# dstage2 contracted over 128 rows with both experts, loads and stores on two queues, half of x_bd placed by GpSimd

## What was changed

`dn_a` and `t2` now hold a token's two experts one above the other on the partitions (64 rows each), so that `dstage2` makes one product of 128 rows for each token in place of two of 64. `dgather_a` writes that layout, and its eviction, now always on VectorE, multiplies by the probabilities. The eviction of `dstage1` becomes four copies of 64 by 256 elements for each chunk, two on ScalarE and two on VectorE; all of `dgather_b` is evicted by ScalarE. GpSimd places the second expert's part of `x_bd`. `spread` takes the probabilities straight from `prob`. One of the first half's two loads of x is issued from ScalarE's queue; the second half's stores are cut into four, the last of them issued by ScalarE. The list of steps is reordered throughout (its lines that are not shown differ in order only, but for `keep.0.1`, one more matmul on a blank tile).

```diff
@@ -70,23 +70,23 @@
 
 PROGRAM = []
 for _word in """
-norm1.0.0 norm1.0.1 norm1.1.0 setup.0.0 norm1.1.1 xnT.0.0 keep.0.2 qkv.0.0 qkv.0.1 squares.0.0 qkv.0.2 qkv.0.3 squares.0.1 xnT.0.1 rms.0.0 parts.0.0
...
-norm2.0.0 values.1.2 tables.0.6 norm2.0.1 scores.1.6 norm2.0.2 norm2.0.3 values.1.3 scores.1.7 xt.0.0 den.1.2 den.1.3 x_bd.0.0 logits.0.0 dcopy.1.0
-values.1.4 values.1.5 top2.0.0 prob.0.0 sel.1.0 route.0.0 values.1.6 x_bd.0.1 gather_b.0.0 gather_b.0.1 slotp.0.0 values.1.7 back.1.0 ocopy.1.0 oT.1.0
...
-dlogits.1.2 dlogits.1.3 dstage2.0.0 dstage2.0.1 dstage2.0.2 top2.1.1 dstage2.0.3 route.1.1 dgather_b.1.0 dgather_b.1.1 dgather_a.1.0 dgather_b.1.2
-dgather_b.1.3 end.0.0 end.0.1 prob.1.1 dgather_a.1.1 dgather_a.1.2 end.0.2 dgather_a.1.3 end.0.3 spread.1.0 dstage1.1.0 dstage1.1.1 dstage1.1.2
-dstage1.1.3 dstage2.1.0 dstage2.1.1 end.0.4 dstage2.1.2 dstage2.1.3 end.1.0 end.1.1 end.1.2 end.1.3 end.1.4
+norm1.0.0 norm1.0.1 xnT.0.0 norm1.1.0 keep.0.2 setup.0.0 norm1.1.1 qkv.0.0 qkv.0.1 squares.0.0 qkv.0.2 qkv.0.3 squares.0.1 xnT.0.1 qkv.0.4 rms.0.0
...
+norm2.0.1 values.1.1 values.1.2 values.1.3 norm2.0.2 norm2.0.3 values.1.4 den.1.1 scores.1.5 xt.0.0 scores.1.6 scores.1.7 logits.0.0 values.1.5
+den.1.2 top2.0.0 prob.0.0 den.1.3 values.1.6 dcopy.1.0 x_bd.0.0 route.0.0 sel.1.0 gather_b.0.0 values.1.7 ocopy.1.0 gather_b.0.1 back.1.0 oT.1.0
...
+dgather_a.0.3 dlogits.1.1 dlogits.1.2 dlogits.1.3 top2.1.1 dstage2.0.0 prob.1.1 dstage2.0.1 dstage2.0.2 route.1.1 dstage2.0.3 end.0.0 spread.1.0
+dgather_b.1.0 dgather_a.1.0 end.0.1 dgather_b.1.1 dgather_a.1.1 dgather_b.1.2 dgather_b.1.3 dgather_a.1.2 dgather_a.1.3 dstage1.1.0 dstage1.1.1
+dstage1.1.2 dstage1.1.3 dstage2.1.0 dstage2.1.1 end.0.2 dstage2.1.2 dstage2.1.3 end.0.3 end.0.4 end.1.0 end.1.1 end.1.2 end.1.3 end.1.4
 """.split():
     _step, _r, _i = _word.split(".")
     PROGRAM.append((_step, int(_r), int(_i)))
@@ -96,11 +96,9 @@
 def emptiers(step, r, i):
     if step == "route" and i == 0:
         return "D"
-    if r == 0 and step in ("dgather_b", "dgather_a"):
-        return "AD"[i % 2]
     return {"xnT": "A", "qkv": "A", "kT": "D", "qT": "D", "sel": "D", "back": "D", "wo": "D", "xt": "A", "logits": "D", "dlogits": "D", "route": "AD", "slotp": "D",
-            "gather_b": "D", "gather_a": "A", "stage1": "A", "stage2": "A", "spread": "D", "dgather_b": "A", "dgather_a": "A",
-            "dstage1": "D"}.get(step, "")
+            "gather_b": "D", "gather_a": "A", "stage1": "A", "stage2": "A", "spread": "D", "dgather_b": "A", "dgather_a": "D",
+            "dstage1": "AD"}.get(step, "")
 
 
 def fill_emptied_by(step, r, i):
@@ -187,9 +185,8 @@
         tab = [sb(f"tab{i}", [P, 2048], F16) for i in range(2)]
         unscale = sb("unscale", [P, 2])
         tab_scale = sb("tab_scale", [P, 2], I32)
-        cst = sb("cst", [P, 5 * P + G])
+        cst = sb("cst", [P, 4 * P])
         ident, iota = cst[:, 0:P], cst[:, P:2 * P]
-        tau_of, g_of = cst[0:HT, 4 * P:5 * P], cst[0:HT, 5 * P:5 * P + G]
         slot_of = [cst[0:HT, P * k:P * k + P] for k in (2, 3)]
         shift, exp_scale = sb("shift", [P, 1]), sb("exp_scale", [P, 1])
 
@@ -221,8 +218,8 @@
 
         h_cols = [a.rearrange("q (o n) -> q o n", o=D1) for a in (late[3][:, :], early[0][:, 0:2 * N])]
         dn_b = late[1][:, :].rearrange("q (g k b) -> q g k b", g=G, k=2)
-        dn_a = late[2][:, :].rearrange("q (g k a) -> q g k a", g=G, k=2)
-        t2 = late[3][:, :].rearrange("q (g k b) -> q g k b", g=G, k=2)
+        dn_a = late[2][:, :].rearrange("q (n a) -> q n a", n=HT)
+        t2 = late[3][:, :].rearrange("q (n b) -> q n b", n=HT)
         stage = [late[i][:, :] for i in (2, 3)]
         ydn = [sb(f"ydn{r}", [P, TH, C]) for r in range(2)]
         gamma_rows = ydn[1][:, 0:2, :]
@@ -235,8 +232,7 @@
         hot_up = [sb(f"hot_up{r}", [P, 2, 2, G]) for r in range(2)]
         hotA, hotB = [[sb(f"hot{ab}{r}", [P, 2, 2, G], BF16) for r in range(2)] for ab in "AB"]
         slot_prob = sb("slot_prob", [P, 2])
-        prob_cols = sb("prob_cols", [HT, 2, G, 2])
-        prob_dn = sb("prob_dn", [P, 2, G, 2])
+        prob_dn = sb("prob_dn", [P, 2, HT])
 
 
         bn = sb("bn", [P, T, 6])
@@ -264,7 +260,7 @@
         names = ["x_loaded0", "x_loaded1", "zeros_ready",
                  "norm1_ready", "norm1_by_A", "norm1_by_D", "squares_ready", "squares_summed", "scaled_ready", "hi_ready",
                  "scores_filled", "probs_ready", "pv_filled", "den_filled", "den_copied", "heads_ready", "centered", "bias_chain", "biases_split", "ring_filled", "ring_by_A", "ring_by_D",
-                 "norm2_factors", "norm2_by_A", "norm2_by_D", "x_bd_by_A", "x_bd_by_D",
+                 "norm2_factors", "norm2_by_A", "norm2_by_D", "x_bd_by_A", "x_bd_by_P",
                  "gap_ready", "gap_exp", "hot_ready", "prob_ready", "a_turned", "h_cols_by_A", "h_cols_by_D",
                  "dstage2_filled", "y_turned", "end_factors", "end_applied", "out_ready0", "out_ready1", "out_stored", "dve_chain"]
         S = {n: sem(n) for n in names}
@@ -294,16 +290,14 @@
         def half(tau):
             return slice(HT * tau, HT * tau + HT)
 
-        def evacuate_gather(eng, bank, copy, step, r, i):
-
-            at = slice(CHUNK * i, CHUNK * i + CHUNK)
-            if step == "dgather_b":
-                if r == 1:
-                    eng.wait_ge(S["ring_filled"], CLOSED["dstage1", 0, CHUNKS - 1])
-                return copy(dn_b[:, :, :, at], bank.rearrange("q (b k g) -> q g k b", b=CHUNK, k=2))
+        def place_t2(copy, eng, bank, r, i, tau):
+
             if r == 1:
                 eng.wait_ge(S["dstage2_filled"], CHUNKS)
-            return copy(dn_a[:, :, :, at], bank.rearrange("q (a k g) -> q g k a", a=CHUNK, k=2))
+            n = G * tau + CHUNK * i
+            for k in range(2):
+                last = copy(t2[half(k), n:n + CHUNK, :], bank.rearrange("q (g k b) -> q g k b", g=CHUNK, k=2)[half(tau), :, k, :])
+            return last
 
         def place_x(copy, r, tau, k):
 
@@ -332,12 +326,16 @@
 
             return bank[:, 0:P].rearrange("e (k s g) -> e s k g", k=2, s=2)
 
+        def store(eng, r, t2h, ts):
+            at = TH * C * t2h + C * ts.start
+            eng.dma_start(out[HT * r:HT * r + HT, at:at + C * (ts.stop - ts.start)], ydn[r][half(t2h), ts, :].rearrange("p t c -> p (t c)"))\
+                .then_inc(S["out_stored"], 16)
+
         @block.sync
         def _(sp):
-            for r in range(2):
-                for t2h in range(2):
-                    sp.dma_start(xin[half(t2h), TH * r:TH * r + TH, :].rearrange("p t c -> p (t c)"),
-                                 x[HT * r:HT * r + HT, TH * C * t2h:TH * C * t2h + TH * C]).then_inc(S[f"x_loaded{r}"], 16)
+            for r, t2h in ((0, 0), (1, 0), (1, 1)):
+                sp.dma_start(xin[half(t2h), TH * r:TH * r + TH, :].rearrange("p t c -> p (t c)"),
+                             x[HT * r:HT * r + HT, TH * C * t2h:TH * C * t2h + TH * C]).then_inc(S[f"x_loaded{r}"], 16)
             for dst, src in [(out_w[:, :, :], w_o_bo), (biases[:, 0:F1 + D1], bias_cols), (picks[:, :], pick_consts)]:
                 sp.dma_start(dst, src).then_inc(s_outw, 16)
             for i in range(2):
@@ -349,16 +347,18 @@
                 sp.dma_start(dst, src).then_inc(s_ffnw, 16)
             for step, r, i in PROGRAM:
                 if step == "end" and i == 4:
-                    sp.wait_ge(S[f"out_ready{r}"], 1 if r == 0 else 1 + TH // 2)
-                    for t2h in range(2):
-                        sp.dma_start(out[HT * r:HT * r + HT, TH * C * t2h:TH * C * t2h + TH * C],
-                                     ydn[r][half(t2h), :, :].rearrange("p t c -> p (t c)")).then_inc(S["out_stored"], 16)
-            sp.wait_ge(S["out_stored"], 64)
+                    for part in range(2 if r else 1):
+                        sp.wait_ge(S[f"out_ready{r}"], 1 + part * TH // 2)
+                        ts = slice(TH // 2 * part, TH // 2 * part + TH // 2) if r else slice(0, TH)
+                        for t2h in range(1 if part else 2):
+                            store(sp, r, t2h, ts)
+            sp.wait_ge(S["out_stored"], 6 * 16)
 
         @block.scalar
         def _(act):
             A = nc.scalar
 
+            act.dma_start(xin[half(1), 0:TH, :].rearrange("p t c -> p (t c)"), x[0:HT, TH * C:2 * TH * C]).then_inc(S["x_loaded0"], 16)
             for dst, src, loaded in [(ident, shape_consts[:, 0:P], s_first), (gam[:, :], ln_affine, s_first),
                                      (wqkv[:, :], w_qkv, s_qkvw), (gamma_rows, gammas, s_gammas)]:
                 act.dma_start(dst, src).then_inc(loaded, 16)
@@ -426,7 +426,7 @@
                     if r == 1:
 
                         act.wait_ge(S["ring_filled"], CLOSED["logits", 0, 0])
-                        act.wait_ge(S["x_bd_by_D"], 2)
+                        act.wait_ge(S["x_bd_by_P"], 2)
                     emptied(copy(xt[:, :, :].rearrange("p t n -> p (t n)"), filled(step, r, i)))
```

(97 more changed lines are left out.)

5 lines of the change are left out of this document (removed).

## The program it belongs to

```python
x = x + _layernorm(attn(_layernorm(x)))
x = x + _layernorm(ffn(_layernorm(x)))

def kmoe(x_flat, W_router, A, B, scale, bias, d_in1, d_in2, d_out1, d_out2, top_k):
    logits = x_flat @ W_router.T
    vals, idx = jax.lax.top_k(logits, top_k)          # 2 of 64 experts
    probs = jax.nn.softmax(vals, axis=-1)
    xs = x_flat.reshape(-1, d_in1, d_in2)
    Y = jnp.einsum('nkoi,nij,nkpj->nkop', A[idx], xs, B[idx])
    out = jnp.einsum('nkop,nk->nop', Y, probs).reshape(-1, d_out1 * d_out2)
    return out * scale + bias

def ffn(x):                                            # 128 tokens of 1024 numbers on each core
    h = kmoe(x_flat, W_up, A_up, B_up, ..., 32, 32, 64, 64, 2)
    h = jax.nn.gelu(h, approximate=False)
    return kmoe(h, W_down, A_down, B_down, ..., 64, 64, 32, 32, 2)
```

## Baseline

| | |
|---|---|
| time, median of 3 runs | 155.23 us (155.21 to 155.92) |
| the profiled execution | 154.43 us, span of the slowest core 152.6 us (all cores 150.4 to 152.6 us) |
| busy share of the span | PE 76%, VectorE (DVE) 68%, ScalarE (ACT) 52%, GpSimd (POOL) 6% |
| chain that ended last, by engine | PE 57%, DVE 17%, ACT 11%, "issue" 8%, DMA 3% |
| 80 to 96 us | PE busy 12.13 us, DVE 13.88, ACT 13.38 |
| 96 to 112 us | PE 14.22 us, DVE 12.07, ACT 9.29 |
| 112 to 128 us | PE 14.43 us, DVE 8.84, ACT 6.71 |
| 128 to 140 us | PE 9.39 us, DVE 6.07, ACT 5.41 |
| x in | 4 transfers of 128 KB from one queue, 4.7 us from issue to landing |
| out | 4 transfers of 128 KB from one queue, 2.4 us from issue to landing |

### Profiler output for the unedited kernel

One profiled execution on the slowest core, in us unless ns is written; L12 is line 12 of the kernel. 1 busy time (PEld: TensorE's weight loads), 2 busy tenths in 40 slices (PEclk: granted clock), 3 DMA queues, 4 the chain that ended last, 5 costly groups with the idle time before them and its releaser, 6 DMA issues.

```text
span 152.6 us, 4908 instructions; the slowest of 8 cores (150.4 to 152.6 us)
## 1 busy us (share of the span) xinstructions
PE 115.5 (76%) x2108; PEld 71.1 (47%) x2108; DVE 103.4 (68%) x337; ACT 80.0 (52%) x128; POOL 9.0 (6%) x13
## 2 busy tenths in 40 slices
PE   0039677999999996899797786987999987795200
PEld 0024342233264222356564554576879886685100
DVE  0388589970659995878989879989347808650491
ACT  2123869459363679961374999758189005900010
POOL 5000000000194000000000000000000000030000
PEclk9999999999999999999999999999999999999955
DMA  4799999000000000000000000000000000030003
GB/s 96 200 306 189 232 189 333 9 4 0 0 0 4 0 0 2 0 4 2 0 4 0 4 0 0 4 0 9 0 4 6 4 4 4 4 71 6 0 0 71
DMA packets 2853, 6.75 MB, mean 44 GB/s; under 512 B 784, under 2 KB 1424, under 8 KB 2448
## 3 DMA queue, kind: packets, MB, share of 16 engines
q1 hardware_dynamic: 2256, 6.05, 15.8%
q10 hardware_dynamic: 576, 0.40, 1.4%
HBM read 5.92 MB, written 0.52 MB: 42 GB/s over the span
## 4 chain that ended last, share of the span: by engine, by line
PE 57%; DVE 17%; ACT 11%; issue 8%; DMA 3%; SPq 0%; DVEq 0%; ACTq 0%
PE psum L856 8%; PE psum L844 7%; PE psum L1014 6%; PE psum L955 5%; PE psum L998 5%; PE psum L931 4%; ACT pT L411 4%; PE psum L943 3%; DVE early L709 3%; DMA xin<-in_x 3%; PE psum L825 3%; DVE early L715 3%; PE psum L868 2%; ACT x_bd L369 2%; PE psum L964 1%
## 5 line engine op out<-in xcount | busy, mean ns | idle before, releaser
L411 ACT ACTIVATE pT<-psum,shift,exp_scale 128x1024 f32<-128x1024 f32 x16 | 18.6, 1201 | 9.8 <-PE psum L844 9.7
L856 PE MATMUL psum<-pT,early 128*64 128x512 f32 x64 | 16.1, 608 | 0.0
L1014 PE MATMUL psum<-late 64*32 64x32 f32 x512 | 9.1, 193 | 3.4 <-issue 3.4
L955 PE MATMUL psum<-early,tt 64*64 64x64 f32 x256 | 9.2, 221 | 2.0 <-DVE early L715 2.0
L1014 PEld LDWEIGHTS psum<-late 64*32 64x32 f32 x512 | 8.5, 110 | 4.6 <-issue 4.6
L369 ACT ACTIVATE x_bd<-xt 32x256 f32<-32x256 f32 x16 | 10.3, 645 | 0.2
L955 PEld LDWEIGHTS psum<-early,tt 64*64 64x64 f32 x256 | 8.1, 135 | 3.9 <-DVE early L715 2.6
L943 PEld LDWEIGHTS psum<-early,x_bd 64*64 64x64 f32 x256 | 8.0, 135 | 3.5 <-issue 2.7
L818 PE MATMUL psum<-cst,xn 128*128 128x128 f32 x8 | 1.7, 348 | 10.3 <-ACT xn L383 10.3
L943 PE MATMUL psum<-early,x_bd 64*64 64x64 f32 x256 | 8.7, 220 | 1.0 <-DVE early L709 1.0
L931 PE MATMUL psum<-up_tab,hot_up 64*128 64x512 f32 x32 | 8.8, 633 | 0.9 <-issue 0.6
(11 more groups left out here) (155 smaller groups left out, 229.9 us busy)
## 6 DMA issues: line engine op xcount, KB each, us to landing
late<-in_a_down SPq DMA_DIRECT2D x2, 512.0 KB, 11.3
late<-in_b_down SPq DMA_DIRECT2D x2, 512.0 KB, 15.3
wdn<-in_w_down SPq DMA_DIRECT2D x1, 1024.0 KB, 17.5
xin<-in_x SPq DMA_DIRECT2D x4, 128.0 KB, 4.7
up_tab<-in_a_up SPq DMA_DIRECT2D x1, 512.0 KB, 6.5
up_tab<-in_b_up SPq DMA_DIRECT2D x1, 512.0 KB, 9.1
out<-ydn SPq DMA_DIRECT2D x4, 128.0 KB, 2.4
cst<-in_shape_consts SPq DMA_DIRECT2D x1, 272.0 KB, 15.6
```

Source lines behind the costliest of these rows:

```text
L411: A.activation(pT[:, n % SLOTS, :, :].rearrange("p h q -> p (h q)"), bank_pair(step, r, i), ACT.Exp, bias=shift[:, 0:1], scale=exp_scale[: ...
L856: last = M(bank_at(O_BANK)[half(h), :], vv[:, i, DH * h:DH * h + DH], pT[:, n % SLOTS, h, :], start=i == 0, stop=i == T - 1)
L955: last = M(bank[half(tau), F1 * p:F1 * p + F1], tt[half(tau), g, :], up_a[half(tau), g, :], start=False, stop=p == CHUNK - 1)
L1014: last = M(pair[to:to + G, D1 * g:D1 * g + D1], t2[half(tau), g, k, :], dn_a[half(tau), g, k, :], start=False, stop=k == 1 and g % (G // 2 ...
```

## Forecast, written ahead of the run

The prediction took TensorE's in-order stream as the bound, at the end the second half's `dstage2` alone. Terms summed to 10 to 11 us, 8 kept for waits a new order moves: 147.0 us, range 143.0 to 151.5 us.

## Timing with the edit

Change in run time: -6.0%.

| | before | after |
|---|---|---|
| time, median | 155.22 us | 145.95 us (145.59 to 146.39) |
| ratio of after to before | | 0.940 (95% interval 0.935 to 0.944) |
| the profiled execution | 154.43 us | 145.59 us |
| its spans, all cores | 150.4 to 152.6 us | 140.6 to 143.7 us |

The account below looks back on a forecast made before the run.

Parts of the forecast that it names:

- loads of x on two queues: Start of the kernel: issuing the loads of x from two queues gives some 0.5 us.
- VectorE freed of `x_bd`, and the denominators' copy earlier: Ahead of gather evictions, VectorE without four `x_bd` copies: about 1.5 us; second denominators' copy before ScalarE's placements: 1 to 2 us.
- first half's `dstage2`: First half's down layer, second stage: halved records gain about 2.5 us of 4.96 us, before the gaps that stay.
- from there to the second half's `dstage1`: Between the halves' down stages: evicting `dgather_b` and `dgather_a` on two engines, not ScalarE alone, gives back about 1.5 us.
- second half's `dstage1`, with its eviction partly on ScalarE: ScalarE's two copies of some 0.64 us a chunk set the pace; the last chunk ends about 1.5 us later.
- second half's `dstage2`: Second half's down layer, second stage: halved records gain 4 to 5 us of 7.39 us, before the gaps that stay.
- stores on two queues: End of the kernel: issuing the stores from two queues gives some 0.5 us.
- The pace of a record: In `dstage2`, a 128-row product costs no more than a 64-row one: 17 ns a record at 32 columns, estimated from `dlogits`.
- The opposite case: GpSimd's placing delays `stage1` in both halves and ScalarE's extra copies eat `dstage2`'s gain: 157 us; chance of slower 0.06.

## Afterwards

### Why the prediction was right in its sum, and which of its terms were not

The forecast was 147.0 us; the kernel took 145.95 us in place of 155.22. **The main cause of the 9.3 us is `dstage2`, which passes half as many records through TensorE.** (A record is one matmul entry of the profile; a float32 product has two.) With the records alone doubled, each product cut into two of 16 columns, the kernel took 153.12 us, 7.2 more. With the whole second stage put back and everything else left changed it took 153.5 us, 7.6 more. Both prices hold in the new order only and are above what `dstage2` gained between the two kernels: on the slowest cores its two runs became shorter by 4.4 us together. With the records doubled the first half's run took 6.8 us, where the kernel before needed 5.0.

The rest of the 9.3 us lies elsewhere. Putting the loads and stores back on one queue costs 1.3 us (147.28 us). The new order and GpSimd's placing show at the second half's logits, which follow the first transposes 2.9 us sooner than before. With the old second stage little of that is left at the end: that kernel was 2 us faster than the one before, and 1.3 of them are the queues'.

Term by term, between the chains of the slowest cores of the two kernels (us gained):

| step | forecast | measured |
|---|---|---|
| loads of x on two queues | 0.5 | 1.3 |
| VectorE freed of `x_bd`, and the denominators' copy earlier | 2.5 to 3.5 | 2.9 up to the second half's logits, then 0.5 lost up to `dstage2` |
| first half's `dstage2` | 2.5 | 0.8 |
| from there to the second half's `dstage1` | about 1.5 | 1.3 |
| second half's `dstage1`, with its eviction partly on ScalarE | about -1.5 | -0.35 |
| second half's `dstage2` | 4 to 5 | 3.6 |
| stores on two queues | 0.5 | -0.15 |
| sum | 10 to 12, said to be 10 to 11, cut to 8 | 8.9 |

- **The pace of a record, right.** The prediction took it that a product of 128 rows costs no more than one of 64. Records of `dstage2` start 17.1 ns apart in the changed kernel and 16.8 ns before, and with half the columns 17.3 ns. So from 64 to 128 rows and from 16 to 32 columns a record costs the same; in `dlogits`, at 64 columns, it took 33 ns. Each record comes with a weight load, and the two were not told apart. The Trainium skill states (TensorE: Matmul & The Clock Gate, section "Wait — 56ns, not 53.3ns?") that matmuls do not start closer together than a floor of about 25 ns, however few columns they have. The trace agrees that there is a floor, but here the records (two for a float32 product) lie closer than 25 ns, at 17, and the measurement decides.
- **The second half's `dstage2`, right but for its size.** Forecast was a gain of 4 to 5 us; it went from 7.39 to 3.81 us on the slowest core, 3.6 us. Of the 7.39 us, 2.81 were two gaps of "issue", in which TensorE waits for nothing that the profile shows; one gap stays in the middle, 1.41 us there and 0.6 to 1.1 us on the other cores.
- **The first half's `dstage2`, over-sized.** Forecast was 2.5 us; it went from 4.96 to 4.13 us on the slowest core (5.0 to 5.3 us over the other cores before, 3.3 to 4.0 after), since a gap of 1.18 us stays, where 0.59 us stood before, and the second half's routing, 0.33 us, stands in the middle.
- **ScalarE's eviction of `dstage1`, mis-sized.** Two copies of 0.64 us a chunk were expected to hold the end back by 1.5 us. They take 379 ns each, 0.76 us a chunk, less than TensorE's 0.97 us for a chunk (3.88 us for four in the kernel before). From the start of the second half's `dstage1` to its `dstage2` it is 4.78 us in place of 4.43. The size was read from copies of `x_bd`, which gather their elements in another pattern and from another memory; the old eviction copies of 128 by 512 out of PSUM at 0.62 us were the nearer rows.
- **The way from the first half's `dstage2` to the second half's `dstage1`, right.** With `dgather_b` on ScalarE and `dgather_a` on VectorE it is 4.1 us in place of 5.4, a gain of 1.3 us. The prediction had "about that back" against the 1.5 us of ScalarE's eviction; as that loss hardly came, it is gain.
- **VectorE freed of `x_bd`, and the denominators' copy ahead of ScalarE's placements: right together, wrong as separate terms.** The prediction counted 1.5 and 1 to 2 us for them as if each could be added to the kernel before, and this adding failed. The earlier copy is part of the new order, and the new order alone, in the kernel before, took 164.1 us, 8.7 us slower. There TensorE waits 2.5 and 3.1 us ahead of `stage1`, since VectorE's copies of `x_bd` stand in its queue ahead of what `stage1` needs. The same is seen the other way round: with VectorE placing in the changed kernel it took 154.55 us, 8.6 more. GpSimd's placing makes the order bearable. What it gives in the old order was not run.
- **What a wait of TensorE costs, not seen.** In that run with VectorE placing in the changed kernel, TensorE stood idle 2.53 us and 3.09 us ahead of `stage1`, after which the granted clock was 0.62 from 71 to 80 us and 0.50 from 100.5 to 106 us, the lower level of 1.2 GHz for part or all of the stretch, and 96 records of `stage1` took 5.39 us in place of 3.02. With the idle times filled by blank matmuls the clock stayed at 0.97 or more, the same records took 3.02 us, and the kernel took 147.9 us. Of the 6.7 us given back, 5.7 lie in the stretches where the clock had been low; most of the rest is a gap of "issue" that is gone from the first half's `dstage2`. The Trainium skill tells of the same chain of waits and lower clock (TensorE: Matmul & The Clock Gate, section "HAM oscillation — how this bites in real kernels"), and this trace agrees.
- **The queues, right in sum, wrong in place.** Half a microsecond was forecast at each end. The first transposes begin at 8.1 to 9.0 us in place of 9.0 to 10.4, about 1.3 us earlier, and the second half's way from its turn to the end is 9.5 us, 9.3 before: the stores gave nothing.
- **The opposite case** (GpSimd so slow that `stage1` waits for it, 157 us) did not come. GpSimd's copy takes 672 ns beside ScalarE's 645, and its last one ends some 4 us or more ahead of ScalarE's in both halves (63.3 against 69.0 us, and 89.2 against 93.4 us).

That the sum came so near is in part luck. The terms of the forecast add to 10 to 12 us, and 8 were kept as a new order moves waits elsewhere, with no row for the size of that cut. It met two runs of `dstage2` that gained 2 to 3 us less than forecast, against a loss in ScalarE that hardly came and an earlier load that gave more.

What stays open is how the costs of order, instruction stream and clock combine: undoing the second stage (7.6 us), the placing (8.6 us) and the queues (1.3 us) one at a time adds to far more than 9.3. Where it was followed, an undoing also lengthened other waits of TensorE: with the old second stage, on one core, 2.02 us for VectorE in place of 1.00 and 1.68 us for ScalarE in place of 0.88, ahead of the first half's `dstage2`.

### What to carry to other kernels

Where small matmuls follow each other at a fixed time for each record, look for contractions that fill only half of the rows: joining two halves of 64 rows halved the records and took 4.4 us out of the two runs of `dstage2` here, at the price of turning one eviction into four copies. A static order and the engine that does a side task are one choice: price them together, and look first for what each makes TensorE wait, because two waits of 2.5 and 3.1 us cost some 5.7 us here in the slower clock behind them. When one step's cost is taken from another's row, take a row with the same source memory and access pattern.

### What the runs showed of the hardware beyond what was expected

GpSimd's copies slow VectorE's. In the changed kernel GpSimd places `x_bd` from 83.49 to 89.2 us, and VectorE's copies of 64 by 256, 0.77 us for two ahead of it, take 1.38 us for two within it. With VectorE placing, so that GpSimd is idle, the same two copies take 0.78 us. The timeline of the changed kernel's slowest core, VectorE and then GpSimd:

```profile
82.81 0.77 DVE L314 COPY late<-gel 64x256 f32<-64x256 f32 x2 [0.39 <-ACT gel L468]
87.33 1.38 DVE L314 COPY late<-gel 64x256 f32<-64x256 f32 x2
```

```profile
83.49 5.74 POOL L307 COPY x_bd<-xt 32x256 f32<-32x256 f32 x8 [20.14 <-ACT xt L369]
```

The Trainium skill states that GpSimd shares its SBUF interfaces with VectorE (GPSIMD Engine Reference, section "1. Specifications"), with contention for VectorE's instructions in a 2-port mode or with two SBUF inputs. The trace agrees that there is contention, about 0.3 us for each of these copies that fell into GpSimd's time; whether they run in such a mode no trace here shows.

The gaps of "issue" in `dstage2` keep time with the instruction queue, which moves blocks of 16 KB. On the slowest core of the kernel before, such transfers end at 122.53, 138.17 and 141.58 us, and the gaps of `dstage2` end at 123.90, 139.53 and 142.98 us; in the changed kernel transfers end at 120.03 and 132.27 us, and the gaps at 121.25 and 133.76 us. On all cores of the eight profiled kernels, each of the 143 gaps of 0.4 us or more in `dstage2` ends 1.2 to 1.6 us after such a transfer. Between the last two gaps of the kernel before stand 128 matmuls, each with its weight load. This fits a TensorE that waits for its next instructions, so that half as many records also mean fewer gaps; no run here tried it by itself.

ScalarE takes 645 ns to place 32 partitions by 256 elements from SBUF, and as long, 640 to 645 ns, for its copies of 64 by 256 from SBUF (`late<-gel` and `early<-gel`), but 379 ns to copy 64 by 256 out of PSUM. So the number of partitions does not make the difference; source and pattern were not told apart.
